# TensorE sums the messages of two groups back ahead of the terms of the group, in the fused FFN loop of a graph layer kernel

## The chip, the cores and the metric

The kernel runs on one core of one Trainium2 chip. The metric is the device time of one execution in microseconds (us); for the kernel before it is 4715.92 us, the median of three runs (4714.51 to 4716.62).

## What is computed

The reference is one layer of a graph network over 6250 nodes with 256 features. Its first half adds a graph attention and a linear attention to x. Its second half, the part that the change touches, is a mixture of four experts whose gate is itself a small graph attention over 131072 edges:

```python
h = (x_flat @ W_gat).reshape(M, HEADS, NUM_EXPERTS)
e = leaky_relu(a_src[src] + a_dst[dst], 0.2)
ee = exp(e - e_max[dst])
alpha = ee / (denom[dst] + 1e-16)
agg = segment_sum(h[src] * alpha[:, :, None], dst) + b_gat
scores = layernorm(agg).reshape(M, HEADS, NUM_EXPERTS).mean(1)
...
for ei in range(NUM_EXPERTS):
    hh = gelu(x @ W1[ei] + b1[ei])
    out = out + g[..., None] * (hh @ W2[ei] + b2[ei])
```

The edges are sorted by destination. The gate's attention (`agg`) and the experts' rows (`hh @ W2 + b2`, for every node and every expert) are made in one fused loop; the top-2 gate and the weighted sum come after it.

## The kernel before

The fused loop is written by hand for each of five engines (`ffn_near`, lines 1119 to 1334), each with its own order, and they meet only in semaphores. Its unit of graph work is a group: four tiles of 128 edges, all tiles of one tile column belonging to one block of 128 destination nodes. There are 212 groups; four of them (u = 0 to 3) make a trip, and beside them each trip does one unit of the experts (four node tiles of one expert, 48 whole units and 4 of a single tile). Trips 0 to 3 and the last five are written out; those between run in a hardware loop of 11 passes of 16 groups each.

What a group k needs, and who does it:

- SyncE loads the destination lanes of the group, 128 KB (`lanes_at`, L1182), and stores the experts' rows (L1007).
- GpSimd gathers the four tiles of source rows from HBM with four indirect DMAs (L1201) into `rows[k % 4]`. Before that it waits for `summed` of group k - 4, which used the same buffer, and for the indices that ScalarE copies (L1208) once group k - 4 has been gathered.
- VectorE, in its step k, works on four groups at once, in this order: the destination one-hots of group k + 3 (`node_one_hots`, L1231), the products of group k + 2 (`products`, L1238: gathered source terms times destination terms), the source one-hots, weights and messages of group k + 1 (`messages`, L1244, L1247, L1250), and the four adds of group k into the accumulator (`add`, L1258). Behind them stands at most one add of an expert's bias (L1001).
- TensorE, in its step k, reads the word that holds the blocks of the group's four tiles (`next_word`, L1170) and does `terms(k)`: twelve small bf16 matmuls (L1310) that bring the destination terms of block b to the edges. Each of them has the table's block in a register that is computed right ahead of it. Then `sums(k - 2)`: four fp32 matmuls (L1320) that add the messages of each tile by destination. Then the expert's first product (`make`, L970) and the second of the unit before (`contract`, L990).

The waits between TensorE and VectorE are these. `terms(k)` waits for the one-hots of group k and for `messages_ready` of group k - 2. `sums(k - 2)` waits for the same messages and for `added`: all adds of group k - 3, because the four sums go to a single PSUM bank (`ps_sum`). `products(k)` waits for `terms_at_edges` of group k; `add(k - 2)` waits for `summed` of group k - 2.

So VectorE's step k - 2 stands between two steps of TensorE: it holds, in this order, products of k, messages of k - 1 and adds of k - 2, and the next sums on TensorE, those of k - 1, wait for these adds.

Of the kernel before, what the change touches and what calls it, by code (L numbers as in the profile page):

```python
# [1111 lines left out]
def ffn_near(nc, m, x, n):  # L1112
# [35 lines left out]
    def loop(eng, group):  # L1148

        for i in range(before):
            for u in range(U):
                group(i, 0, i, u)
        with eng.Fori(1, last // NE) as j:
            for q in range(NE):
                for u in range(U):
                    group(j * NE + q, j, q, u)
        for i in range(last, trips):
            for u in range(U):
                group(i, i // NE, i % NE, u)  # L1160

    def is_group(k):
        return not isinstance(k, int) or 0 <= k < groups

    def is_unit(a):
        return not isinstance(a, int) or 0 <= a < x.UNITS

    def next_word(eng, i, u):

        return eng.value_load(m.blocks_of[g][0:1, bass.ds(i * U + u, 1)], min_val=0, max_val=BASE ** U - 1)  # L1170

    def block_of(word, t):
        return word // BASE ** t % BASE
# [127 lines left out]
    def pe(eng):  # L1301
        def terms(k, u, word):
            o = u % 2
            eng.wait_ge(one_hot_t_ready, k + 1)
            if not isinstance(k, int) or k >= 2:
                eng.wait_ge(messages_ready, k - 1)
            for t in range(TG):
                b = block_of(word, t)
                for c in range(3):
                    ins = nc.tensor.matmul(ps_e[o][:, t, :], one_hot_t[o][:, t, :],  # L1310
                                           m.terms[:, bass.ds(b, 1), c, :].rearrange("p o w -> p (o w)"),
                                           start=c == 0, stop=c == 2)
            ins.then_inc(terms_at_edges, 1)

        def sums(k, u):
            eng.wait_ge(messages_ready, k + 1)
            if not isinstance(k, int) or k:
                eng.wait_ge(added, k * TG)
            for t in range(TG):
                ins = nc.tensor.matmul(ps_sum[:, t, :], one_hot[u % 2][:, t, :], rows[u][:, t, 0:g.acc], start=True, stop=True)  # L1320
            ins.then_inc(summed, 1)

        def group(i, j, q, u):
            k = i * U + u
            word = next_word(eng, i, u)
            terms(k, u, word)
            if is_group(k - 2):
                sums(k - 2, (u - 2) % U)
            if is_unit(i):
                x.make(eng, nc, i, j, q, u)  # L1330
            if is_unit(i - 1) and u < x.tiles(i - 1):
                x.contract(eng, nc, i - 1, (q + 3) % NE, (q + 1) % 2, u)

        loop(eng, group)
        for k in (groups - 2, groups - 1):
            sums(k, k % U)
# [825 lines left out]
```

## Time and profile before

| what | value |
|---|---|
| time, median of 3 runs | 4715.92 us |
| the profiled execution, its time | 4702.74 us |
| the profiled execution, its span | 4701.0 us |
| TensorE busy (matmul) | 3407.6 us, 72% of the span |
| VectorE busy | 3010.6 us, 64% |
| GpSimd busy | 2435.5 us, 52% |
| fused loop, from the first gather to the last add | 3494 to 4590 us of the span |
| mean granted TensorE clock, in shares of full speed | 0.768 |

The span runs from the first to the last instruction of the profiled execution. Times in the rows are microseconds from its start. "PE" is TensorE's matmuls, "PEld" its weight loads, "DVE" VectorE, "ACT" ScalarE, "POOL" GpSimd, "SP" SyncE. "PEclk" is the clock that TensorE was granted, as a share of 2.4 GHz; it is either at 2.4 or at 1.2 GHz, so 0.97 in a stretch means that 6% of it ran at 1.2 GHz.

### The profile page before, as it was taken

What the parts mean: (1) busy time and instruction counts of PE and PEld (TensorE: products, weight loads), DVE (VectorE), ACT (ScalarE), POOL (GpSimd) and SP (SyncE); (2) the same over time, 40 slices, a digit from 0 to 9 for tenths busy, and PEclk for the clock granted to TensorE, in tenths of its full rate; (3) what the DMA queues carried; (4) which work ended last, traced back from release to release, by engine and by line L of the source; (5) the groups of instructions that cost most, each with busy time, mean ns of one, the idle gap of its engine ahead of it and who ended that gap; (6) DMA issues with size and microseconds to landing.
All of it is one profiled execution on the core that took longest, in us unless ns stands there. A gap on an engine that the chain in (4) does not pass through costs nothing. (4 is left out here: it accounts for less than half of the span.)

```text
span 4701.0 us, 75074 instructions
## 1 busy us (share of the span) xinstructions
PE 3407.6 (72%) x18587; PEld 2469.9 (53%) x18588; DVE 3010.6 (64%) x7342; ACT 640.0 (14%) x1781; POOL 2435.5 (52%) x2585
## 2 busy tenths in 40 slices
PE   3978611477777777777777777677759999999980
PEld 3766401355555555555555555455537777677770
DVE  8988887666666666666666666455555555455448
ACT  5433200000000000000000000033321111111110
POOL 0000000477777777777777777400027777777760
PEclk7988755677777778777777778655559999999965
DMA  3111100455555555555555555711113333343337
GB/s 110 51 34 38 41 0 8 107 138 137 138 137 137 138 138 138 137 137 136 138 137 138 137 137 137 102 61 33 32 37 63 64 67 67 60 67 66 60 51 274
DMA packets 298002, 449.95 MB, mean 96 GB/s; under 512 B 71846, under 2 KB 227963, under 8 KB 297740
## 3 DMA queue, kind: packets, MB, share of 16 engines
q0 software_dynamic: 109600, 253.07, 24.0%
q1 hardware_dynamic: 159778, 166.10, 12.2%
q10 hardware_dynamic: 28490, 29.36, 2.2%
q8 instruction: 40, 0.66, 0.1%
q14 instruction: 94, 0.77, 0.1%
HBM read 392.75 MB, written 55.55 MB: 95 GB/s over the span
## 5 line engine op out<-in xcount | busy, mean ns | idle before, releaser
L1399 POOL DMA_INDIRECT slots<-gnn_table,slots x1712 | 1621.3, 947 | 580.4 <-issue 498.6
L1504 PE MATMUL bank<-slots 128*128 128x260 f32 x3424 | 1244.6, 527 | 2.6 <-DVE slots L1453 2.6
L1201 POOL DMA_INDIRECT slots<-ffn_table,slots x848 | 801.1, 945 | 748.9 <-ACT slots L1208 468.4
L1504 PEld LDWEIGHTS bank<-slots 128*128 128x128 f32 x3424 | 848.2, 259 | 166.9 <-DVE slots L1453 3.3
L1496 PE MATMUL four_banks<-terms,slots 128*128 x5136 | 416.2, 173 | 604.3 <-DVE slots L1453 561.3
L1496 PEld LDWEIGHTS four_banks<-terms,slots 128*128 128x128 bf16 x5136 | 311.7, 99 | 907.8 <-issue 836.7
L1453 DVE TENSOR_TENSOR slots<-slots,four_banks 128x1040 f32<-128x1040 f32 x428 | 529.3, 1237 | 14.8
L1461 DVE TENSOR_TENSOR acc<-acc,bank 128x260 f32 x856 | 362.4, 423 | 150.0 <-DVE acc L1461 100.5
L1444 DVE TENSOR_TENSOR slots<-slots,four_banks 128x32 f32<-128x32 f32 x428 | 81.2, 190 | 488.4 <-DMA slots<-gnn_table,slots 487.2
L452 POOL DMA_INDIRECT acc<-ffn_ranked,slots x9 | 8.7, 967 | 738.9 <-DMA ffn_ranked<-acc 736.5
L990 PE MATMUL bank<-weights,slots 128*128 128x256 f32 x1568 | 381.0, 387 | 0.0
L1432 DVE TENSOR_TENSOR slots<-four_banks,weights 128x512 f32<-128x512 f32 x428 | 294.4, 688 | 126.2 <-issue 126.2
L990 PEld LDWEIGHTS bank<-weights,slots 128*128 128x128 f32 x1568 | 307.2, 196 | 127.9 <-issue 94.0
L1415 ACT COPY slots<-weights 128x4 int32 (+1 forms) x428 | 83.3, 195 | 2081.4 <-DMA slots<-gnn_table,slots 2051.2
L231 DVE TENSOR_TENSOR acc<-acc 128x512 f32<-128x512 f32 (+2 forms) x352 | 314.0, 892 | 44.0 <-ACT acc L309 32.4
L232 DVE TENSOR_TENSOR acc<-acc 128x512 f32<-128x512 f32 (+2 forms) x352 | 311.8, 886 | 0.0
L281 PE MATMUL four_banks<-ident,acc 128*128 128x128 f32 x352 | 75.6, 386 | 278.0 <-DVE acc L232 273.2
L1258 DVE TENSOR_TENSOR acc_f<-acc_f,bank 128x20 f32 x848 | 148.9, 176 | 170.7 <-DVE acc_f L1258 159.7
L1320 PE MATMUL bank<-slots 128*128 128x20 f32 x1696 | 236.1, 276 | 6.1 <-DVE acc_f L1258 6.0
L1320 PEld LDWEIGHTS bank<-slots 128*128 128x128 f32 x1696 | 219.2, 202 | 7.3 <-issue 6.3
L281 PEld LDWEIGHTS four_banks<-ident,acc 128*128 128x128 f32 x352 | 60.2, 200 | 293.1 <-DVE acc L232 286.9
L970 PE MATMUL bank<-wide,weights 128*128 (+2 forms) x416 | 209.5, 630 | 0.0
(324 smaller groups left out, 3730.4 us busy)
## 6 DMA issues: line engine op xcount, KB each, us to landing
slots<-gnn_lanes SPq DMA_DIRECT2D x428, 128.0 KB, 3.1
slots<-gnn_table,slots POOLq DMA_INDIRECT x1712
slots<-ffn_lanes SPq DMA_DIRECT2D x212, 128.0 KB
expert_rows<-slots SPq DMA_DIRECT2D x48, 512.0 KB
wide<-expert_rows SPq DMA_DIRECT2D x12, 2048.0 KB, 9.9
slots<-ffn_table,slots POOLq DMA_INDIRECT x848
slots<-phi_q ACTq DMA_DIRECT2D x49, 256.0 KB, 2.6
gnn_table<-slots SPq DMA_DIRECT2D x49, 130.0 KB, 2.0
```

The lines of the kernel that those rows point to most:

```text
L231: dve.tensor_tensor(to_lo, lo, hi, ALU.min).then_inc(t.step, 1)
L232: dve.tensor_tensor(to_hi, lo, hi, ALU.max).then_inc(t.step, 1)
L970: last = nc.tensor.matmul(self.ps_make[c % 2][:, 0:nt * P], self.w1[:, e, k, c * P:(c + 1) * P], self.turned[:, bass.ds(j * self.ST, nt), ...
L990: last = nc.tensor.matmul(self.ps_y[bank], self.hidden[o][:, c, t * P:(t + 1) * P], self.w2[:, e, c, :], start=c == 0, stop=c == self.FC - 1)
L1201: eng.indirect_dma_start(out=rows[u][:, t, :], out_offset=None, in_=m.table[g], in_offset=bass.IndirectOffsetOnAxis(ap=slot_index[u][:, t: ...
L1320: ins = nc.tensor.matmul(ps_sum[:, t, :], one_hot[u % 2][:, t, :], rows[u][:, t, 0:g.acc], start=True, stop=True)
L1399: eng.indirect_dma_start(out=rows[u][:, t, :], out_offset=None, in_=m.table[g], in_offset=bass.IndirectOffsetOnAxis(ap=slot_index[u][:, t: ...
L1432: eng.tensor_tensor(one_hot[u], lanes_of_block.unsqueeze(1).broadcast_to([P, TG, P]), lanes, ALU.is_equal).then_inc(one_hot_ready, 1)
L1453: eng.tensor_tensor(msg, msg, weight[o].unsqueeze(3).broadcast_to([P, TG, H, W]), ALU.mult).then_inc(messages_ready, 1)
L1461: eng.tensor_tensor(at, at, ps_sum[u % 2][j], ALU.add).then_inc(added, 1)
L1496: last = nc.tensor.matmul(ps_e[o][:, t, :], one_hot_t[o][:, t, :], m.terms[:, bass.ds(b, 1), c, :].rearrange("p o w -> p (o w)"), start=c ...
L1504: last = nc.tensor.matmul(ps_sum[u % 2][t // g.tp], one_hot[u][:, t, :], rows[u][:, t, 0:g.acc], start=t % g.tp == 0, stop=t % g.tp == g.t ...
```

## The change

In TensorE's step of the fused loop, `sums(k - 2)` is issued ahead of `terms(k)`. The read of the word of blocks stays first. The loop of the first half of the kernel (`groups_near`) and the last two sums behind the loop stay as they are.

```diff
@@ -1323,9 +1323,9 @@
         def group(i, j, q, u):
             k = i * U + u
             word = next_word(eng, i, u)
-            terms(k, u, word)
             if is_group(k - 2):
                 sums(k - 2, (u - 2) % U)
+            terms(k, u, word)
             if is_unit(i):
                 x.make(eng, nc, i, j, q, u)
             if is_unit(i - 1) and u < x.tiles(i - 1):
```

TensorE's instructions in the last step of a pass of the hardware loop, before: "ISA" ahead of each small matmul is the register computation of its block.

```order
L1170 ISA x2
L1310 ISA
L1310 MATMUL four_banks<-terms,slots 128x8
...
L1310 ISA
L1310 MATMUL four_banks<-terms,slots 128x8
L1320 MATMUL bank<-slots 128x20 x4
L970 MATMUL bank<-wide,weights 128x512 x2
L990 MATMUL bank<-weights,slots 128x256 x4
L1154 UNCONDITIONAL_BRANCH
```

The same place in the changed kernel:

```order
L1170 ISA x2
L1320 MATMUL bank<-slots 128x20 x4
L1310 ISA
L1310 MATMUL four_banks<-terms,slots 128x8
...
L1310 ISA
L1310 MATMUL four_banks<-terms,slots 128x8
L970 MATMUL bank<-wide,weights 128x512 x2
L990 MATMUL bank<-weights,slots 128x256 x4
L1154 UNCONDITIONAL_BRANCH
```

The four sums have moved past the twelve register computations and the twelve small matmuls of the terms; nothing else on TensorE has moved, and the other engines' instructions are the same.

## Rows read from the trace of the kernel before

**Rows 1.** Busy time by stretch: us, then PE, PEld, DVE, ACT, POOL busy (xcount), PEclk, DMA share, GB/s.
```profile
3600.00:3800.00 200.00, 197.22 (x1255) 142.60 (x1254) 101.27 (x390) 33.92 (x79) 146.82 (x156) 0.98 0.38 65
3800.00:4000.00 200.00, 198.57 (x1283) 144.63 (x1282) 102.20 (x397) 35.28 (x81) 151.24 (x161) 1.00 0.37 66
4000.00:4200.00 200.00, 197.28 (x1244) 142.31 (x1243) 102.04 (x394) 32.99 (x77) 146.32 (x156) 0.97 0.36 65
4200.00:4400.00 200.00, 198.66 (x1258) 143.68 (x1257) 102.25 (x395) 34.73 (x79) 149.09 (x159) 0.97 0.36 63
4400.00:4500.00 100.00, 96.70 (x604) 71.49 (x603) 48.07 (x186) 14.37 (x37) 71.50 (x76) 0.93 0.38 64
4500.00:4600.00 100.00, 72.32 (x425) 62.10 (x423) 45.68 (x173) 8.20 (x26) 56.73 (x60) 0.59 0.26 51
```

**Rows 2.** Timeline of GpSimd's gathers, the first and the last: start, duration, instruction.
```profile
3494.03 0.94 POOL L1201 DMA_INDIRECT slots<-ffn_table,slots  x1 [467.77 <-ACT slots L1208]
...
4575.36 0.94 POOL L1201 DMA_INDIRECT slots<-ffn_table,slots  x1 [0.30 <-issue]
```

**Rows 3.** Waits, 3490 to 4620 us: us in total, times, longest us.
```profile
DVE slots L1238 <- DMA slots<-ffn_table,slots: 162.0, 89, 4.5
...
DVE slots L1238 <- PE four_banks L1310: 84.0, 74, 3.8
...
POOL slots L1201 <- PE bank L1320: 37.2, 66, 2.7
```

**Rows 4.** Timeline, one undisturbed step of TensorE.
```profile
3901.00 0.45 PE L1310 MATMUL four_banks<-terms,slots 128*128 x12
...
3901.31 1.05 PE L1320 MATMUL bank<-slots 128*128 128x20 f32 x8
...
3902.20 1.96 PE L970 MATMUL bank<-wide,weights 128*128 x4
...
3905.73 0.45 PE L1310 MATMUL four_banks<-terms,slots 128*128 x12
```

**Rows 5.** Timeline around a late gather and a pass's end; here sums come late.
```profile
3669.24 0.19 DVE L1238 TENSOR_TENSOR slots<-slots,four_banks 128x32 f32<-128x32 f32 x1 [3.66 <-DMA slots<-ffn_table,slots]
...
3670.22 0.24 DVE L1250 TENSOR_TENSOR slots<-slots,four_banks 128x80 f32<-128x80 f32 x1
...
3670.76 1.85 PE L1310 MATMUL four_banks<-terms,slots 128*128 x12 [0.36 <-DVE slots L1250]
...
3671.70 0.17 DVE L1258 TENSOR_TENSOR acc_f<-acc_f,bank 128x20 f32 x1 [0.21 <-DVE acc_f L1258]
...
3672.56 1.26 PE L1320 MATMUL bank<-slots 128*128 128x20 f32 x8
...
3673.64 3.44 PE L970 MATMUL four_banks<-wide,weights 128*128 x4
...
3675.70 0.35 DVE L1231 TENSOR_SCALAR slots<-slots 128x512 bf16<-128x512 bf16 x1 [3.47 <-issue]
3675.97 0.18 DVE L1238 TENSOR_TENSOR slots<-slots,four_banks 128x32 f32<-128x32 f32 x1
...
3679.66 0.18 DVE L1238 TENSOR_TENSOR slots<-slots,four_banks 128x32 f32<-128x32 f32 x1
```

**Rows 6.** Timeline, the loop's end: the last add of a step, the sums behind it.
```profile
4582.06 0.18 DVE L1258 TENSOR_TENSOR acc_f<-acc_f,bank 128x20 f32 x1 [0.21 <-DVE acc_f L1258]
...
4582.38 1.87 PE L1320 MATMUL bank<-slots 128*128 128x20 f32 x8 [4.19 <-DVE acc_f L1258]
```

**Rows 7.** Timeline, products right behind the first terms.
```profile
3502.33 1.88 PE L1310 MATMUL four_banks<-terms,slots 128*128 x12 [31.38 <-DVE slots L1231]
...
3504.25 0.19 DVE L1238 TENSOR_TENSOR slots<-slots,four_banks 128x32 f32<-128x32 f32 x1 [1.86 <-PE four_banks L1310]
```

**Rows 8.** Timeline, the two longest idle times of VectorE at a pass's end.
```profile
3759.11 0.35 DVE L1231 TENSOR_SCALAR slots<-slots 128x512 bf16<-128x512 bf16 x1 [4.91 <-issue]
...
4085.26 0.35 DVE L1231 TENSOR_SCALAR slots<-slots 128x512 bf16<-128x512 bf16 x1 [5.62 <-issue]
```

**Rows 9.** Timeline of TensorE near the loop's end, at 1.2 GHz.
```profile
4551.35 1.87 PE L1320 MATMUL bank<-slots 128*128 128x20 f32 x8
4553.05 1.20 PE L970 MATMUL four_banks<-wide,weights 128*128 128x128 f32 x4
4554.04 0.83 PE L1310 MATMUL four_banks<-terms,slots 128*128 x12
```

**Rows 10.** Timeline, products of groups 15 and 211.
```profile
3575.94 0.19 DVE L1238 TENSOR_TENSOR slots<-slots,four_banks 128x32 f32<-128x32 f32 x1 [1.09 <-DMA slots<-ffn_table,slots]
...
4579.63 0.19 DVE L1238 TENSOR_TENSOR slots<-slots,four_banks 128x32 f32<-128x32 f32 x1 [3.99 <-DMA slots<-ffn_table,slots]
```

## The prediction

> **What bounds the loop now.** I read the busy time by stretch first, to see which engine is full where. From 3600 to 4400 us TensorE looks busy for 99% of the time at a clock of 0.97 to 1.00, VectorE for half of it [rows 1]. A busy TensorE is pipelined work, so I asked next for the step itself: in an undisturbed one the terms start at 3901.00 and the next terms at 3905.73 [rows 4]. TensorE could do a step in 4.73 us, made of 0.31 until the sums start, 0.89 for them, and 3.53 for the experts' two products.
>
> The loop is slower than that, because of GpSimd. Its 848 gathers start between 3494.03 and 4575.36 [rows 2]: 1081.3 us for 847 intervals, 1.277 each. Undisturbed gathers follow each other with 0.94 busy and 0.30 issue, 1.25 with rounding, so a group costs 4.99 us and all of them 1058. Only 23 us are stalls. Some of them stand in the waits: GpSimd waited 66 times for the sums, 37.2 us in all [rows 3], of which 0.30 each is the ordinary gap. So the present order is GpSimd at 4.99 us a group, TensorE with 4.73, and VectorE with 3.69, the distance of two products (3675.97, 3679.66) that wait for nothing [rows 5]. TensorE has 0.26 us a group with which to catch up after a disturbance.
>
> Disturbances are of three kinds. A gather lands late: products waited for the gather 89 times, 162.0 us [rows 3]. At the end of each of the passes of the hardware loop VectorE branches back and does nothing for 3.47 us [rows 5], twice for 4.91 and 5.62 [rows 8]; 10 such places lie in the loop. And after an idle stretch of TensorE its clock falls to 1.2 GHz for a while: the experts' first product takes 3.44 us [rows 5] in place of 1.96 [rows 4].
>
> **What the change moves.** Today terms and sums of a step wait for different things. The terms need the messages of group k - 2; the sums behind them need the adds of group k - 3, which VectorE does after those messages. After a late gather this is seen: messages end at 3670.46, the terms start at 3670.76 and take 1.85 us, and meanwhile the adds run, until 3671.87; the sums start at 3672.56 [rows 5]. The terms take 1.85 us there and 0.45 when TensorE's queue was filled ahead [rows 4, 5]: 1.85 is the pace of the twelve register computations. Before the change they are hidden behind the experts' products or behind the adds.
>
> With the sums first, the terms stand behind the wait for the adds, and VectorE's products stand behind the terms, and the next adds behind the products. That closes a circle that did not exist. Its length:
> - products to the end of the adds: from 3669.24 to 3671.87, 2.63 us [rows 5];
> - the last add to the sums: from 4582.24 to 4582.38, 0.14 us [rows 6];
> - the terms' pace: 0.30 from a released wait to the first one and 1.85 for the twelve [rows 5]. It is counted at the lower bound from the end of the adds (the 0.14 is then within it) and at the upper bound from the start of the sums. The sums themselves, 1.05 us [rows 4], run beside it;
> - terms to products: 3504.21 to 3504.25, 0.04 us [rows 7].
>
> Together 2.63 + 0.30 + 1.85 + 0.04 = 4.82 at the lower, 4.96 at the upper bound. I take 4.96, because four matmuls and one more wait are passed in between. GpSimd's 4.99 still rules an undisturbed group, but the 0.26 us of recovery shrink to 0.03.
>
> What is gained: the sums come up to 0.55 us earlier after a late gather (they could start at 3672.01, not at 3672.56 [rows 5]), and so does GpSimd's next gather. I cost this at nothing, since the next sums come later by more. No queue of another engine is passed; the lanes of SyncE, the gelu of ScalarE and the experts' bias follow with a slack that the changed step does not use up. The last two sums, behind the loop, stay where they are.
>
> **The sum.** I follow the products from group 15 (3575.94) to group 211 (4579.63) [rows 10], 1003.7 us and 196 steps.
> - 169 steps of 4.96: 838.2.
> - 10 steps over a pass's end, 6.73 each (3669.24 to 3675.97 [rows 5]): 67.3. VectorE's idle time is longer than the circle there, so this does not change. The two long ones add 4.91 + 5.62 - 2 x 3.47 = 3.6.
> - 17 steps near the end, where the clock is mostly at 1.2 GHz [rows 1]. The sums then hold TensorE for 1.70 us, the terms take 0.83 behind them [rows 9]: 2.63 + 0.14 + 1.70 + 0.83 + 0.04 = 5.34, together 90.8.
> - The low clock ahead of that. In the five stretches from 3600 to 4500 us it costs 0.02 x 200 + 0.03 x 200 + 0.03 x 200 + 0.07 x 100 = 23 us of full speed [rows 1]. TensorE's own step is 0.23 us shorter than the circle, which takes up little of a lump of 1.5 us; I take 18, between 0 and 23.
> - Late gathers. The longest wait was 4.5 us [rows 3]; a circle that runs behind hides most of it. Between 0 and 30, I take 10.
>
> The end is at 3575.94 + 838.2 + 67.3 + 3.6 + 90.8 + 18 + 10 = 4603.8, which is 24 us later than 4579.63. What follows it is unchanged. The profiled execution took 4702.7, 13 less than the median of 4715.9; I add the 24, rounded to 25, to the median: **4741 us**, slower by 0.5%. About 0.2%, or 9.4 us, is what a measurement of this kernel can tell from no change.
>
> With the lower bound of 4.82 the first term shrinks by 24 us; the circle is then hidden as TensorE's 4.73 is now, and the time is about 4716.
>
> **A rule of the clock.** In the rows the low clock follows a stretch in which TensorE has little to do: it idles 0.36 us ahead of the terms at 3670.76, spreads twelve small matmuls over 1.85 us, and then the product takes 3.44 us [rows 5]. The changed order spreads the twelve in every step, so the same drop could come often. The Trainium skill, "TensorE: Matmul & The Clock Gate", section "A second HAM failure mode: psum-queue depth-cycling", tells of a kernel in which short idle times between groups of matmuls were enough to make the clock swing; by it the changed loop would run colder, which is the third rival.
>
> **Rivals.**
> - *No change, 4716 us.* The circle stays at its lower bound and GpSimd's 4.99 rules on. For it: GpSimd is the slowest engine now. Against: the upper bound is 0.03 from GpSimd's pace, and 10 passes need recovery of 6.73 - 4.99 = 1.74 us each. Chance 0.18.
> - *Faster, 4704 us.* The row buffers come free earlier. If each of GpSimd's stalls (21 or so, of 23 us in all) ended 0.55 us sooner, that is 12 us; all of them gone would give 4693. It decides if the sums, not the terms and products, end the disturbed steps, that is if the circle is shorter than TensorE's 4.73. For it: 66 waits for the sums [rows 3]. Against: the waits of products for terms, 84.0 us [rows 3], are longer, and grow. Chance 0.10.
> - *The clock falls, 4820 us.* If 30% of the 188 steps up to 4450 ran at 1.2 GHz, the mean clock would be 0.85 and a step 4.73 / 0.85 = 5.56 us, 0.57 over GpSimd's, 107 us in all. Against: small gaps of 0.2 us occur in each step already, at a clock of 0.97 to 1.00 [rows 1]. Chance 0.08.
> - My forecast, slower by 10 to 60 us: 0.64.
>
> **Chances and range.** Slower by over 0.2%: 0.64 + 0.08 = 0.72; the same 0.18; faster 0.10. The high end takes the unknown terms at their upper ends, 5 for the clock and 20 for late gathers, and 12 more for a circle longer by 0.07 in all steps: 4778. The low end reaches over no change to the faster case's 12 us: 4704. Left out are the cold loop and half of the faster one.
>
> **What would show it.** In the changed kernel's trace the sums should start 0.1 to 0.2 us after the last add in most steps, the terms should take 1.1 to 1.9 us where they took 0.45, VectorE's waits for terms should grow from 84 us to 200 or more, its waits for gathers shrink from 162, and GpSimd's waits for sums grow from 37 to 60 or more. The idle time at a pass's end stays. I am wrong if the waits for terms stay below 120 us, or if the steps between products in an undisturbed stretch stay at 4.99 and recover after a pass's end within five steps.

## The result, and the profile after

The changed kernel takes 4742.74 us (median, 4738.95 to 4745.22), the kernel before 4715.22 us in the same comparison: the ratio is 1.0058 with a 95% interval of 1.0041 to 1.0076. It is slower, by 27.5 us. In a later comparison with more executions the ratio of the same two kernels was 1.0066 (1.0053 to 1.0080). The forecast was 4741 us, 25 us over the kernel before. Of the 11 executions of one kernel below, the one with one tile of terms ahead of the sums, one took 6745.11 us and the others 4695.88 to 4706.85; it is left out of that kernel's ratio.

The busy time by stretch, with the columns of [rows 1]:

```profile
3600.00:3800.00 200.00, 196.06 (x1194) 142.42 (x1193) 98.50 (x379) 31.41 (x76) 143.49 (x152) 0.98 0.37 62
3800.00:4000.00 200.00, 196.79 (x1214) 142.92 (x1213) 97.72 (x376) 30.93 (x75) 141.58 (x150) 0.98 0.38 64
4000.00:4200.00 200.00, 195.40 (x1208) 142.88 (x1206) 97.42 (x375) 31.28 (x76) 141.56 (x151) 0.98 0.36 61
4200.00:4400.00 200.00, 197.78 (x1221) 144.66 (x1221) 98.87 (x380) 31.50 (x76) 143.81 (x153) 0.98 0.36 63
```

All engines execute fewer instructions in a stretch than before: GpSimd 150 to 153 gathers in 200 us where it did 156 to 161. The clock is at 0.98 in all four, where it was at 0.97 to 1.00 [rows 1]. TensorE still looks full, at 98%: its busy time does not show who is late. The waits do (3490 to 4660 us, with the columns of [rows 3]):

```profile
DVE slots L1238 <- PE four_banks L1310: 266.7, 195, 4.0
...
POOL slots L1201 <- PE bank L1320: 49.5, 43, 2.8
...
PE bank L1320 <- DVE acc_f L1258: 44.9, 30, 3.5
...
DVE slots L1238 <- DMA slots<-ffn_table,slots: 16.7, 7, 3.4
```

VectorE waited for a gather 89 times before [rows 3] and 7 times now. It waits for TensorE's terms in 195 of 212 groups, 266.7 us where it was 84.0. The data are there; what VectorE lacks is the terms. One undisturbed step in the timeline (start, duration, instruction; TensorE and VectorE):

```profile
3958.76 1.89 PE L990 MATMUL bank<-weights,slots 128*128 128x256 f32 x8
...
3959.61 0.18 DVE L1258 TENSOR_TENSOR acc_f<-acc_f,bank 128x20 f32 x1 [0.21 <-DVE acc_f L1258]
...
3960.49 0.96 PE L1320 MATMUL bank<-slots 128*128 128x20 f32 x8
...
3961.30 0.91 PE L1310 MATMUL four_banks<-terms,slots 128*128 x12
3962.06 1.96 PE L970 MATMUL four_banks<-wide,weights 128*128 x4
3962.24 0.19 DVE L1238 TENSOR_TENSOR slots<-slots,four_banks 128x32 f32<-128x32 f32 x1 [1.14 <-PE four_banks L1310]
...
3964.70 0.18 DVE L1258 TENSOR_TENSOR acc_f<-acc_f,bank 128x20 f32 x1 [0.21 <-DVE acc_f L1258]
...
3965.59 0.96 PE L1320 MATMUL bank<-slots 128*128 128x20 f32 x8
...
3966.40 0.88 PE L1310 MATMUL four_banks<-terms,slots 128*128 x12
...
3967.32 0.19 DVE L1238 TENSOR_TENSOR slots<-slots,four_banks 128x32 f32<-128x32 f32 x1 [1.32 <-PE four_banks L1310]
```

From products to products are 5.08 us (3962.24 to 3967.32), more than GpSimd's 4.99. The circle reads: products 3962.24, adds done 3964.88, terms done 3967.28, products 3967.32. That is 2.64 + 2.40 + 0.04.

```profile
L1310 PEldq FUSED_REGOPS  x12: 46/46/156, 3898.5 to 3900.3; - x12
...
L1310 PE MATMUL four_banks<-terms,slots x12: 166/167/169, 3901.0 to 3901.3; 128*128 x12
```

```profile
L1310 PEldq FUSED_REGOPS  x12: 46/46/156, 3965.3 to 3967.0; - x12
...
L1310 PE MATMUL four_banks<-terms,slots x12: 166/166/177, 3966.4 to 3967.1; 128*128 x12
```

From the first to the last computation it is 1.73 us in both. Before, they were done 0.7 us ahead of the first small matmul; now they begin 0.4 us behind the last add (3964.88), and the last matmul starts 0.1 us behind the last of them.

### The profile page after: what moved, and what is told of

The parts are those of the page before. It is cut to its first block and busy times, and to the rows that moved or that the text cites. A ratio compares the mean times of both kernels' runs of the same rounds, so it can differ in the third digit from the quotient of the medians.

```text
span 4740.0 us, 75118 instructions
## 1 busy us (share of the span) xinstructions
PE 3441.7 (73%) x18587; PEld 2499.1 (53%) x18588; DVE 3011.8 (64%) x7342; ACT 633.5 (13%) x1781; POOL 2436.7 (51%) x2585
## 5 line engine op out<-in xcount | busy, mean ns | idle before, releaser
L1504 PEld LDWEIGHTS bank<-slots 128*128 128x128 f32 x3424 | 852.7, 261 | 168.9 <-DVE slots L1453 3.0
L1496 PE MATMUL four_banks<-terms,slots 128*128 x5136 | 417.8, 173 | 596.3 <-DVE slots L1453 553.0
L1444 DVE TENSOR_TENSOR slots<-slots,four_banks 128x32 f32<-128x32 f32 x428 | 81.3, 190 | 493.6 <-DMA slots<-gnn_table,slots 492.4
L1320 PEld LDWEIGHTS bank<-slots 128*128 128x128 f32 x1696 | 231.3, 200 | 65.2 <-issue 55.0
L1320 PE MATMUL bank<-slots 128*128 128x20 f32 x1696 | 218.0, 264 | 44.9 <-DVE acc_f L1258 44.9
L1238 DVE TENSOR_TENSOR slots<-slots,four_banks 128x32 f32<-128x32 f32 x212 | 40.2, 190 | 283.3 <-PE four_banks L1310 266.7
L1310 PE MATMUL four_banks<-terms,slots 128*128 x2544 | 184.3, 170 | 34.5 <-DVE slots L1231 31.3
```

The source lines that it names most:

```text
L1496: last = nc.tensor.matmul(ps_e[o][:, t, :], one_hot_t[o][:, t, :], m.terms[:, bass.ds(b, 1), c, :].rearrange("p o w -> p (o w)"), start=c ...
L1504: last = nc.tensor.matmul(ps_sum[u % 2][t // g.tp], one_hot[u][:, t, :], rows[u][:, t, 0:g.acc], start=t % g.tp == 0, stop=t % g.tp == g.t ...
```

## The experiments

The kernels ran in three series, each beside the kernel before, whose median was 4706.5 us in the first, 4703.2 in the second and 4703.3 in the third. So ratios are compared, not times.

**Is it the wait, or the array time of the sums?** The terms were split around the sums: those of `n` tiles ahead, the others behind. The waits of the terms stay ahead of the first tile, and their release behind the last.

```diff
-            if is_group(k - 2):
-                sums(k - 2, (u - 2) % U)
-            terms(k, u, word)
+            terms(k, u, word, range(n))
+            if is_group(k - 2):
+                sums(k - 2, (u - 2) % U)
+            terms(k, u, word, range(n, TG))
```

Two and two:

> Terms of two tiles, the sums, then the terms of the other two. Theory of the circle (adds, sums' wait, register-paced terms, products, adds; 5.04 us measured in the changed kernel): six of the twelve small matmuls leave it, at about 0.155 us each, so it is 4.1 us and hidden under TensorE's 4.73. Expected: the time of before, 4716 within 5 us, VectorE's waits for terms near 84 us. Rival (the loss is TensorE's array time: 0.89 us of sums ahead of the last terms, however many terms stand behind): 4742 as in the changed kernel.

Measured: 4699.99 us, ratio 0.9981 (0.9972 to 0.9990). The loss is gone, though 0.89 us of sums still stand ahead of the last terms; the time is even 6.5 us under that of before (by the medians), a little more than the 5 us that I had allowed. The waits of that kernel (columns as above):

```profile
DVE slots L1238 <- PE four_banks L1311: 151.1, 152, 3.8
DVE slots L1238 <- DMA slots<-ffn_table,slots: 93.7, 46, 4.7
```

VectorE waits for gathers again, 46 times; its waits for terms were to be near 84 us and are 151.1, so the terms do come later than before, but not so late that it matters.

One and three:

> Terms of one tile, the sums, then the terms of the other three. Theory of the circle: 5.04 - 3 x 0.155 = 4.58 us, just under TensorE's 4.73: recovery is nearly that of before. Expected 4716 to 4722. Rival (array time): 4742.

Measured: 4703.57 us, ratio 0.9990 (0.9981 to 0.9999). Three quarters of the terms stand behind the sums and nothing is lost. Three and one:

> Terms of three tiles, the sums, then the terms of the last. Theory of the circle: 5.04 - 9 x 0.155 = 3.6 us, no longer than VectorE's own 3.69: the loop of before, with sums that leave 0.3 us sooner than behind all terms. Expected 0 to 10 us under before, as with two and two. If the gain of two and two came from the sums' earlier place, this one's is smaller.

Measured: 4701.17 us, ratio 0.9992 (0.9983 to 1.0001). The series from none to all of the terms ahead of the sums is 1.0066, 0.9990, 0.9981, 0.9992, 1. That is a threshold, not a slope: the loss is there only when all twelve stand behind the wait. This is what a circle does that is longer than GpSimd's step with twelve (5.08 us) and shorter with nine (by estimate 5.08 less 3 x 0.155, about 4.6); array time, which is the same in the first four, would have cost the same.

**Is it the wait for the adds?** Two PSUM banks for the sums let them wait for older adds:

```diff
-    lanes_of_block = m.four[:, 512:512 + P]
+    lanes_of_block = m.iota_n[:, :]
-    ps_sum = m.ps[0][:, 0:TG * g.acc].rearrange("p (t w) -> p t w", t=TG)
+    ps_sum = [bank[:, 0:TG * g.acc].rearrange("p (t w) -> p t w", t=TG) for bank in (m.ps[0][:, :], m.four[:, 512:1024])]
...
-            if not isinstance(k, int) or k:
-                eng.wait_ge(added, k * TG)
+            if not isinstance(k, int) or k >= 2:
+                eng.wait_ge(added, k * TG - TG)
```

> Sums first as in the change, but two PSUM banks for the sums, so that they wait for the adds of four groups back instead of three (the block's lane numbers move to SBUF to make room). Theory of the circle: the wait for the adds is what closes it; without it the terms follow the messages again. Expected 4705 to 4720. Rival (the sums' place alone costs): 4742.

Measured: 4705.61 us, ratio 1.0003 (0.9994 to 1.0012). And with the terms first:

> The control for the two banks: the order of before, with the second bank and the lane numbers in SBUF. Both theories: 4716 within 5 us; a lower value would say that the wait for the adds cost something before as well.

Measured: 4717.03 us, ratio 1.0022 (1.0013 to 1.0031), which neither theory expected (4716 stood for the time of before, which was 4706.5 in that series). So with the wait loosened the order of the change is not slower but faster, by 11.4 us. The two banks have a price of their own, and it is not in TensorE. GpSimd's gathers in the groups by line, from 3600 to 4450 us (shapes xcount, busy us, mean ns, idle before), first of the kernel before:

```profile
L1201 POOL DMA_INDIRECT slots<-ffn_table,slots x667 | 630.1, 945 | 220.9 <-issue 191.2 <-PE bank L1320 29.4 <-ACT slots L1208 0.3
```

and of the two-bank kernel with the terms first:

```profile
L1201 POOL DMA_INDIRECT slots<-ffn_table,slots x658 | 635.2, 965 | 215.7 <-issue 183.2 <-PE bank L1319 17.5 <-PE four_banks L1319 13.8
```

A gather takes 965 ns, not 945. Over 848 gathers that is 17 us of the engine that sets the pace. The cause is the move of the block's lane numbers from PSUM to SBUF, since VectorE's comparison (L1244) then reads both of its operands from SBUF. No run had that move alone, but the gathers show it one by one. Of the 657 that start from 3600 to 4450 us, 30 take more than 1.1 us, and each of the 30 starts while that comparison runs; the gathers that start outside a comparison take 948 ns in the mean. With the sums first and two banks it is 37 of 662, again all in a comparison. Before, none of 667 takes more than 1.05 us. One of the long ones, in the two-bank kernel with the terms first:

```profile
3815.43 0.69 DVE L1244 TENSOR_TENSOR slots<-iota_n,weights 128x512 f32<-128x512 f32 x1
...
3815.52 1.42 POOL L1201 DMA_INDIRECT slots<-ffn_table,slots  x1 [0.30 <-issue]
```

The gather starts 0.09 us into the comparison and takes 0.48 us longer than the usual 0.94. The Trainium skill, "SBUF — State Buffer", section "Who interferes with whom", tells of a pair of SBUF ports that VectorE and GpSimd share, and of VectorE instructions with two inputs in SBUF that contend for it with GpSimd's reads. The trace agrees: 30 gathers of 657 are held up, and the mean of all grows by 0.02 us.

**Is it the register computations?** Every small matmul of the terms has a computation of its block ahead of it. With the block fixed they fall away (the kernel leaves out the choice of the block, so its gate is computed from the terms of block 0):

```diff
             for t in range(TG):
-                b = block_of(word, t)
+                b = 0
```

> The order of the change, but every small matmul of the terms reads block 0, at an address that needs no register computation (the destination terms are those of block 0 for all edges). The waits are those of the changed kernel. Theory of the circle: without the register pace it is 2.65 + 0.14 + 0.89 + 0.3 + 0.3 + 0.2, about 4.4 us, hidden under TensorE's 4.73. Expected 4716 within 6 us. Rival (the wait for the adds costs by itself, whatever the pace of the terms): 4735 to 4742.

Measured: 4699.06 us, ratio 0.9992 (0.9984 to 1.0001): the order and the waits of the change, and no loss. The timeline of that kernel:

```profile
3958.72 0.44 PE L1310 MATMUL four_banks<-terms,slots 128*128 128x8 bf16 x12
...
3959.20 0.19 DVE L1238 TENSOR_TENSOR slots<-slots,four_banks 128x32 f32<-128x32 f32 x1 [2.48 <-PE four_banks L1310]
...
3963.84 0.19 DVE L1238 TENSOR_TENSOR slots<-slots,four_banks 128x32 f32<-128x32 f32 x1 [0.92 <-PE four_banks L1310]
```

The twelve take 0.44 us and the step between products is 4.64 (3959.20 to 3963.84). The control:

> The control for the fixed block: the order of before, terms of block 0 without register computation (the same terms are left out). Both theories: 4710 to 4716, since the computations were hidden.

Measured: 4693.71 us, ratio 0.9979 (0.9971 to 0.9988). So in the order of before the computations cost about 10 us as well, where I had expected 0 to 6. The step of [rows 5] shows one place where they are not hidden, behind a late gather; no run shows that all of the 10 us lies in such steps. The two orders then differ by 0.0013, 5 us: the rest of the change's cost, where 27 to 33 were. No run takes this rest apart.

**A dose.** First three more matmuls, `for t in (0, *range(TG))`:

> The order of the change, with the three small matmuls of tile 0 done twice (15 for 12). Theory of the circle: it grows by 3 x 0.155 = 0.46 us to 5.50; over some 170 steps that is 79 us. Expected 4742 + 79 = 4821. Rival (array time): three small matmuls take 0.08 us, hidden by GpSimd or 14 us at most, 4742 to 4756.

Measured: 4733.07 us, ratio 1.0066 (1.0052 to 1.0079), no more than the change alone. My expectation of 4821 failed. The reason lies in the program: the order of instructions on TensorE shows 15 matmuls but still 12 register computations, since the repeated matmuls use addresses that are already in registers. The trace has 3180 matmuls on this line and 2544 computations, as many as in the changed kernel.

```order
L1310 ISA
L1310 MATMUL four_banks<-terms,slots 128x8 x4
L1310 ISA
```

The control:

> The control for the repeated terms: the order of before, 15 small matmuls. TensorE's step grows by 0.08 us to 4.81, still under GpSimd's 4.99; less is left for recovery. Both theories: 4716 to 4724.

Measured: 4700.54 us, ratio 0.9996 (0.9988 to 1.0005). So the number of small matmuls is free in both orders, and by itself this pair cannot tell the circle from a fixed cost. The second dose adds computations. Three matmuls read the same block from its third column on, at addresses of their own, and are overwritten by the real ones:

```diff
+            b = block_of(word, 0)
+            for c in range(3):
+                nc.tensor.matmul(ps_e[o][:, 0, 2:], one_hot_t[o][:, 0, :],
+                                 m.terms[:, bass.ds(b, 1), c, 2:].rearrange("p o w -> p (o w)"),
+                                 start=c == 0, stop=c == 2)
             for t in range(TG):
                 b = block_of(word, t)
```

It ran beside the changed kernel itself:

> The changed kernel itself, in one job with the next three, so that all four have the same times of before beside them. Expected: ratio 1.0058 again, within its interval of 1.0041 to 1.0076; the step between products 5.04 to 5.08 us.

Measured: 4736.15 us, ratio 1.0066 (1.0053 to 1.0080).

> The order of the change, with three more small matmuls whose block addresses have to be computed anew (15 register computations for 12, where the run with repeated terms had 15 matmuls but 12 computations). Theory of the circle, paced by register computations: 5.05 + 3 x 0.125 to 0.155 = 5.42 to 5.51 us a step, 63 to 78 us over 169 steps, so 4793 to 4810 where before is at 4705. Rival (a fixed cost of the order, or array time): no more than 10 us over the changed kernel.

Measured: 4796.59 us, ratio 1.0198 (1.0184 to 1.0212), 60 us above the changed kernel. Its products:

```profile
4026.40 0.19 DVE L1238 TENSOR_TENSOR slots<-slots,four_banks 128x32 f32<-128x32 f32 x1 [1.39 <-PE four_banks L1315]
4031.87 0.19 DVE L1238 TENSOR_TENSOR slots<-slots,four_banks 128x32 f32<-128x32 f32 x1 [1.76 <-PE four_banks L1315]
4037.31 0.19 DVE L1238 TENSOR_TENSOR slots<-slots,four_banks 128x32 f32<-128x32 f32 x1 [1.76 <-PE four_banks L1315]
```

The steps are 5.47 and 5.44 us; 5.08 + 3 x 0.125 = 5.46. Over 169 steps that is 63 us, of which 60 are seen. The trace has 3180 register computations for the terms, 15 a group. GpSimd's waits for the sums, in the same view as above:

```profile
POOL slots L1201 <- PE bank L1325: 139.2, 149, 2.9
```

The control:

> The control: the order of before with the same 15 register computations. They are hidden behind the experts' products and show only after a late gather (about 20 times 0.4 us). Both theories: 0 to 8 us over before.

Measured: 4709.10 us, ratio 1.0011 (1.0002 to 1.0020). The same three computations cost 6 us where the terms stand ahead of the wait, and 60 where they stand behind it.

## Why the prediction was right

**The mechanism.** The closed circle of adds, terms, products and adds is shown in three places, each of which takes the loss away when it is opened (the wait, the place of the terms, the computations; with the last, 5 us remain), and by the dose that lengthens it. Neither sign of being wrong came: the waits for terms did not stay below 120 us, and the undisturbed steps did not stay at 4.99 (5.08 is also the median of all steps).

**Its length.** The forecast was 4.96 us, as the upper bound; it is 5.08. Products to adds were right (2.63, measured 2.64), terms to products as well (0.04). From the end of the adds to the end of the terms I had 0.14 + 0.30 + 1.85 = 2.29; it is 2.40. The upper bound was thus no bound, and the sequencer's records say which term was too small. In [rows 5] the first computation begins 0.14 us behind the messages (3670.60) and the terms end 2.01 behind it (3672.61). In the changed kernel they end 2.00 behind the first computation, so the pace was right; but that computation begins 0.40 us behind the last add (3965.28 against 3964.88). Passing the sums' wait and four matmuls costs 0.26 more, where I had put 0.14. Over 169 steps 0.12 is 20 us too few.

**What balanced it.** The products went from 3584.35 (group 15) to 4615.84 (group 211), rows of the changed kernel:

```profile
3584.35 0.19 DVE L1238 TENSOR_TENSOR slots<-slots,four_banks 128x32 f32<-128x32 f32 x1 [1.37 <-PE four_banks L1310]
...
4615.84 0.19 DVE L1238 TENSOR_TENSOR slots<-slots,four_banks 128x32 f32<-128x32 f32 x1 [3.08 <-DMA slots<-ffn_table,slots]
```

That is 1031.5 us, where 1027.9 were forecast and 1003.7 measured before [rows 10]. The trace has a value for each term:

| term | forecast, us | measured, us |
|---|---|---|
| 169 steps of the circle | 838.2 (4.96) | 858.5 (5.08) |
| 10 steps over a pass's end | 70.9 | 69.7 |
| the last 17 steps | 90.8 | 86.3 |
| low clock and late gathers (measured: the rest) | 28 | 17.0 |

The clock was at 0.98 to 1.00 from 3600 to 4500 us, and products waited for a gather only 7 times. For the last 17 steps I had added the array's times at 1.2 GHz, 5.34 a step; they are 5.08 in the mean, and took 85.8 us before, so the change cost nothing there. That is one more sign that the computations set the step, not the array. In sum, a step that was 20 us too short met other terms that were 17 too large. That they cancelled is luck: the path and the direction were understood, the hit within 4 us was not. The first 15 groups, which I had not counted, took another 5 us longer (3497.30 to 3584.35, against 3494.03 to 3575.94).

**What should have been seen.** The waits for terms were to grow to 200 or more (266.7), those for gathers to shrink (16.7), both right. GpSimd's waits for the sums were to be 60 or more and are 49.5: wrong in size. The sums were to start 0.1 to 0.2 us after the last add; they start 0.70 after it (3959.79 to 3960.49), because TensorE is still at the experts' product. The terms were to take 1.1 to 1.9 us and take 0.91: by the sequencer's records of the next step, seven of the twelve are computed before the first small matmul starts (3966.40), while the product and the sums still run. Both corrections say the same: the circle runs through the stream of register computations, which starts when the wait is passed, and not through the matmuls, which the fixed block and the two doses show.

**The rivals.** Faster: the mechanism exists. With the circle open, sums ahead of the terms are 11.4 us faster (two banks), near the 12 us of that rival, and two and two are faster than before by 0.0019, or 6.5 us by the medians. In the change itself it is outweighed. No change: it needed the circle at its lower bound of 4.82, and it is 5.08. The cold clock: the granted clock did not fall (0.98 before and after, from 3600 to 4450 us). The Trainium skill, "TensorE: Matmul & The Clock Gate", section "A second HAM failure mode: psum-queue depth-cycling", has nothing to bear it out here.

## What to carry to other kernels

When two steps of an engine swap places, follow every wait once around: if one engine's first step now waits for the other's last, while the other's first step waits for what stands behind it, nothing overlaps any more, and the sum of both decides. Count in such a circle what the sequencer has to compute ahead of each instruction: behind the wait for the adds the 12 computations could no longer be done ahead of time. They took 1.7 us here, and the 12 matmuls alone 0.44. Splitting the moved work around the wait, one or two tiles on each side, kept the earlier sums without the circle: two and two, at 0.9981, was the fastest kernel by its median that computes the reference, though the intervals of the three splits overlap.

## What was not expected

- The repeated matmuls cost nothing in either order (1.0066 against 1.0066, 0.9996 against 1): the price is per new address, about 0.12 us behind the wait (0.37 us for three), not per matmul.
- Some of GpSimd's gathers became up to 0.5 us longer, 20 ns in the mean, when one operand of a VectorE comparison moved from PSUM to SBUF with the second bank. In the order of before that cost 10.5 us, and the bank gave nothing there: GpSimd's waits for the sums were 37.3 us against 37.2.
- VectorE's idle time at a pass's end, 3.81 us in this row of the changed kernel and up to 5.62 before [rows 8], belongs to the branch back: VectorE's branch is at 3764.07 in the trace, its next work at 3768.21. TensorE's matmuls follow each other without such a gap over its own branch, at 3751.44.

```profile
3768.21 0.35 DVE L1231 TENSOR_SCALAR slots<-slots 128x512 bf16<-128x512 bf16 x1 [3.81 <-issue]
```

The Trainium skill, "Runtime: NRT & Kernel Launch", section "Instruction fetch mechanics", says that a branch out of the fetched pages stalls an engine, and that TensorE holds four times as many instructions as most others. The trace agrees with the difference between the two engines, but no run here tried a shorter loop, so the cause of the idle time stays open.
